# A third PSUM bank for the maximum scores of cross attention, and other moments for four loads

**Profile.** One profiled execution on the slowest core, in us unless ns is written; L12 is line 12 of the kernel. 1 busy time (PEld: TensorE's weight loads), 2 busy tenths in 40 slices (PEclk: granted clock), 3 DMA queues, 4 the chain that ended last, 5 costly groups with the idle time before them and its releaser, 6 DMA issues.

```text
span 1011.9 us, 15606 instructions
## 1 busy us (share of the span) xinstructions
PE 960.2 (95%) x5904; PEld 797.7 (79%) x5904; DVE 579.8 (57%) x1005; ACT 435.1 (43%) x843; POOL 319.1 (32%) x276
## 2 busy tenths in 40 slices
PE   6997999998899999999999999999999988999998
PEld 4886999987778878878887887887887775778886
DVE  5663334236766766766776776776766744333331
ACT  3432223131455565555565565565555533511000
POOL 1200000300243553553453454354354343700000
PEclk9997999999999999999999999999999998999999
DMA  6748687572325425425415415515527666386642
GB/s 189 221 117 195 219 254 258 194 194 65 77 75 115 114 60 130 115 50 140 115 43 143 119 39 135 122 49 127 121 57 197 177 181 205 116 243 189 210 142 84
DMA packets 112794, 141.60 MB, mean 140 GB/s; under 512 B 30688, under 2 KB 90208, under 8 KB 112720
## 3 DMA queue, kind: packets, MB, share of 16 engines
q1 hardware_dynamic: 109552, 129.07, 47.7%
q10 hardware_dynamic: 3168, 11.54, 3.1%
HBM read 95.98 MB, written 38.21 MB: 133 GB/s over the span
## 4 chain that ended last, share of the span: by engine, by line
PE 79%; DVE 10%; DMA 3%; ACT 3%; issue 3%; SPq 2%; POOL 0%; ACTq 0%; DVEq 0%; POOLq 0%
PE ps L753 12%; PE ps L754 11%; PE ps L755 11%; PE ps L944 8%; PE ps L959 7%; PE ps L932 7%; PE ps L895 5%; PE ps L897 4%; PE ps L838 4%; PE ps L899 4%; DVE maxima L1312 4%; DVE k_stack L1236 3%; PE ps L995 2%; DMA inv_tile<-inv_scratch 1%; PE ps L793 1%
## 5 line engine op out<-in xcount | busy, mean ns | idle before, releaser
L1312 DVE TENSOR_REDUCE maxima<-ps 112x1 f32<-112x375 f32 x512 | 269.3, 542 | 82.2 <-PE ps L944 73.8
L1121 ACT ACTIVATE probs<-ps 125x448 f32<-125x448 f32 x384 | 209.0, 545 | 174.2 <-PE ps L932 173.2
L735 POOL TENSOR_TENSOR prob_sum<-probs 125x448 f32<-125x448 f32 x128 | 145.6, 1154 | 345.9 <-ACT probs L1121 344.5
L944 PE MATMUL ps<-k_stack,q_stack 96*112 96x376 f32 x512 | 183.8, 359 | 24.6 <-DVE maxima L1312 19.6
L741 POOL TENSOR_TENSOR prob_sum<-prob_sum,probs 125x448 f32<-125x448 f32 x128 | 147.3, 1158 | 31.9 <-ACT probs L1121 30.1
L932 PE MATMUL ps<-q_stack,k_stack 97*125 97x448 f32 x384 | 144.0, 375 | 0.0
L944 PEld LDWEIGHTS ps<-k_stack,q_stack 96*112 96x112 f32 x512 | 90.8, 177 | 47.9 <-DVE maxima L1312 40.3
L895 PE MATMUL ps<-wv_hi,ct_hi 128*125 128x256 f32 x384 | 111.7, 291 | 0.0
L899 PE MATMUL ps<-wv_hi,ct_lo 128*125 128x256 f32 x384 | 108.7, 283 | 0.0
L897 PE MATMUL ps<-wv_lo,ct_hi 128*125 128x256 f32 x384 | 108.6, 283 | 0.0
L1230 DVE TENSOR_TENSOR ct_lo<-ps,ct_hi 128x375 fp32r<-128x375 f32 x128 | 70.2, 549 | 55.3 <-ACT ct_hi L1055 55.3
(11 more groups left out here) (85 smaller groups left out, 1471.3 us busy)
## 6 DMA issues: line engine op xcount, KB each, us to landing
ctx_in<-in_ctx_dram SPq DMA_DIRECT2D x16, 1344.0 KB
q_stack<-q_scratch SPq DMA_DIRECT2D x96, 224.0 KB, 4.4
x_in<-in_x_dram SPq DMA_DIRECT2D x8, 896.0 KB, 9.2
q_scratch<-q_out_hi SPq DMA_DIRECT2D x16, 448.0 KB, 3.3
q_scratch<-q_out_lo SPq DMA_DIRECT2D x16, 448.0 KB, 4.2
attn_scratch<-attn SPq DMA_DIRECT2D x32, 224.0 KB, 4.4
attn_rows<-attn_scratch SPq DMA_DIRECT2D x14, 512.0 KB, 5.0
inv_tile<-inv_scratch SPq DMA_DIRECT2D x56, 128.0 KB, 5.5
```

What stands on the lines that cost most here:

```text
L944: mm = pe.matmul(ps[0:NQ, NAT + i % 2, 0:NTE], qst[nxt][0:STK, g, rr * NQ:(rr + 1) * NQ], kst[nxt][0:STK, g, :], start=True, stop=True)
L1121: act.activation(probs[:, c, j, :], ps[0:TR, score_bank(i), 0:QH], ACT.Exp, scale=SM).then_inc(exp_done, 1)
L1312: dve.tensor_reduce(maxima[:, h, i:i + 1], ps[0:NQ, NAT + i % 2, 0:NT], AX.X, ALU.max).then_inc(max_done, 1)
```

**Old kernel.**

| what | before |
|---|---|
| time, median of three runs | 1009.2 us |
| the profiled execution: its time, its span | 1013.88 us, 1011.9 us |
| busy: TensorE, VectorE, ScalarE, GpSimd | 960.2, 579.8, 435.1, 319.1 us |
| TensorE waits for maxima (line 1312 frees line 944), whole span | 19.6 us in 23 waits, longest 3.4 |
| of these from 250 to 285, 285 to 780, 780 to 1012 us | 3.2, 6.8, 8.5 us |
| TensorE waits for the placed A of the output weight, 70 to 120 us | 7.2 us, one wait |
| VectorE waits for the load of that A | 13.1 us, one wait |
| mean of the natural-score matmul (line 944), from 400 to 700 us | 355 ns (median 337) |

**Computes.**

```python
def lora(x, W, A, B): return x @ W + 2.0 * (x @ A @ B)
q = lora(x, Wq, Aq, Bq)            # 16 x 112 x 1024 -> 32 heads of 32
k = lora(ctx, Wk, Ak, Bk)          # 16 x 375 x 1024 -> 8 heads of 32
v = lora(ctx, Wv, Av, Bv)
scores = q @ k.T / sqrt(32)        # each key head serves 4 query heads
out = x + lora(softmax(scores) @ v, Wo, Ao, Bo)
```

**Patch.** In key halves (h = 1) of batches before B-2 the natural scores rotate over three banks, the third being VB, where the values stood, after they have been copied out. The maxima of a half are turned into bank NAT + h instead of NAT, and in halves with keys M stands at 0.825 of the half's order instead of 0.805, behind P (0.815). SyncE loads the A and B of the output weight before the last query store of group 0 instead of after that store and the first context load, and issues the first context load in query group 2. The eight left blocks of the output weight are loaded one per step in steps 4 to 11 instead of all in step 13. The attention rows and reciprocals of output tile 0 are loaded in step 13 instead of at the start of step 14, the rows of tile 1 at the start of step 14 instead of in its second half; the reciprocals of tile 1 stay in that half. VectorE's and ScalarE's work on tile 1 moves from 0.25 and 0.3 of its half to 0.35 and 0.4.

```diff
--- before.py
+++ after.py
@@ -65,6 +65,7 @@
 O_TURN = (1, 2)
 O_FOLDS = {(1, 4): 0, (1, 6): 1, (2, 0): 2, (2, 2): 3, (2, 4): 4, (2, 6): 5, (3, 0): 6, (3, 2): 7}
 WO_KEEP = 7
+LEFT_FROM = 4
 
 
 
@@ -80,6 +81,8 @@
     + [(f"{kind}1", j, 0.82) for kind in "EF" for j in range(JH)],
     key=lambda item: item[2])
 
+LATE_M = 0.825
+
 
 COST = {"S": QH, "P": 16 * QH, "N": NTE, "M": 2 * NQ, "V": 3 * KVW, "T": 2 * NT, "K": 2.7 * NTE,
         "O": 3 * BANK}
@@ -87,7 +90,7 @@
 
 
 
-EXTRA = {"U": [("X", 0, 0.35), ("Y", 0, 0.5)], "O0": [("X", 1, 0.25), ("Y", 1, 0.3)],
+EXTRA = {"U": [("X", 0, 0.35), ("Y", 0, 0.5)], "O0": [("X", 1, 0.35), ("Y", 1, 0.4)],
          "O1": [("X", 2, 0.2), ("Y", 2, 0.6)], "O2": [("X", 3, 0.2), ("Y", 3, 0.45)]}
 
 
@@ -112,6 +115,8 @@
     need = {"S": "A", "P": "A", "D": "D", "A": "D", "I": "G", "J": "G", "N": "N", "M": "N",
             "E0": "K", "F0": "K", "E1": "K", "F1": "K"}
     plan = [item for item in PLAN if need[item[0]] in has]
+    if "K" in has:
+        plan = [item if item[0] != "M" else ("M", 0, LATE_M) for item in plan]
     plan = sorted(plan + [item for name in EXTRA if name in has for item in EXTRA[name]], key=lambda item: item[2])
     order, at = [], 0
     total = sum(COST.get(piece[0], 0) for piece in dense + plan)
@@ -133,6 +138,11 @@
 
 def score_bank(i):
     return DEN if i in S_IN_DEN else STB
+
+
+def natural_banks(b, h):
+
+    return (NAT, NAT + 1, VB) if h == 1 and b < B - 2 else (NAT, NAT + 1)
 
 
 def at_least(eng, sem, n):
@@ -417,7 +427,7 @@
             for pair in range((B - 4) // 2):
                 step(pair, 1, full)
                 step(pair, 2, full)
-            step(B // 2 - 2, 1, (full[0] | {"L"}, (full[1] | {"L"}) - {"C"}))
+            step(B // 2 - 2, 1, (full[0] | {"L"}, full[1] - {"C"}))
             step(B // 2 - 1, 0, ({"A", "D", "V", "N", "U"}, {"A", "D", "G", "N", "O0"}))
             step(B // 2 - 1, 1, ({"A", "D", "O1"}, {"A", "D", "G", "O2"}))
 
@@ -548,14 +558,15 @@
             load_ab(2)
             for n in range(2):
                 load_raw(2, n)
-            for n in range(QS // 2, QS):
-                store_q(0, n)
-            load_ctx(0)
+            store_q(0, QS - 2)
             load_ab(W_O)
+            store_q(0, QS - 1)
             for n in range(2):
                 load_raw(W_O, n)
             for g in range(1, GROUPS - 1):
                 next_x(g)
+                if g == GROUPS - 2:
+                    load_ctx(0)
                 for n in range(QS):
                     rows_q(g, n)
             for n in range(QS - 1):
@@ -605,6 +616,10 @@
                                  ).then_inc(inv_in[par], 16)
 
             def load_attn(t):
+                load_rows(t)
+                load_inv(t, t % 2)
+
+            def load_rows(t):
 
                 last = min((t * P + P - 1) // NQ + 1, B)
                 for h in range(HALVES):
@@ -612,7 +627,6 @@
                 sp.wait_ge(inv_stored, 16 * last)
                 at_least(sp, at_lo_set, t - 1)
                 sp.dma_start(at_raw[t % 2][:, :, :], at_scr[:, :, t * P:(t + 1) * P]).then_inc(at_in[t % 2], 16)
-                load_inv(t, t % 2)
 
             def load_left(k):
 
@@ -630,10 +644,6 @@
             def step(pair, off, has):
                 b = 2 * pair + off
                 for h in range(HALVES):
-                    if "U" in has[h]:
-                        load_attn(0)
-                        sp.wait_ge(k_done, 2 * B)
-                        load_right(0)
                     for kind, i, k in half_order(h, has[h]):
                         if kind == "A":
                             store_attn(b - 1 + h, 1 - h)
@@ -657,12 +667,19 @@
                             sp.dma_start(qst[(off + 1) % 2][STK:STM, h * JH:(h + 1) * JH, :].bitcast(F32)
                                          .rearrange("p j (r q) -> p (j r) q", r=RH),
                                          neg_max[:, h, :].bitcast(F32)).then_inc(m_in[h], 16)
-                        elif kind == "S" and i % 3 == 2 and "L" in has[h]:
-                            sp.wait_ge(st_done, NS * (2 * b + h) + i + 1)
-                            load_left(h * KC // 2 + i // 3)
+                        elif kind == "S" and i == 5 and h == 0 and LEFT_FROM <= b < LEFT_FROM + KC:
+                            load_left(b - LEFT_FROM)
+                        elif kind == "S" and i == 5 and "L" in has[h]:
+                            load_rows(0)
+                            load_inv(0, 0)
+                        elif kind == "S" and i == 0 and "U" in has[h]:
+                            sp.wait_ge(ct_turned, B * KC)
+                            load_rows(1)
+                            sp.wait_ge(k_done, 2 * B)
+                            load_right(0)
                         elif kind == "S" and i == 0 and "O0" in has[h]:
                             sp.wait_ge(v_done, 2 * B)
-                            load_attn(1)
+                            load_inv(1, 1)
                             load_residual(sp, 0)
                             load_right(1)
                             load_attn(2)
@@ -933,20 +950,24 @@
                                       qst[cur][0:STM, g, :], start=True, stop=True).then_inc(st_done, 1)
                         elif kind == "N":
 
-
+                            banks = natural_banks(b, h)
                             if i == 0:
                                 pe.wait_ge(q_in[h][nxt], 48 * (pair + (off + 1) // 2 + 1))
                                 pe.wait_ge(k_in[h][nxt], 16 * (pair + (off + 1) // 2 + 1))
                                 pe.wait_ge(k_lo_set, JH * (m + 1))
+                            if len(banks) == 3 and i == 2:
+                                pe.wait_ge(v_set, 2 * (b + 1) + 2)
+                            if i == 1 - h:
                                 at_least(pe, m_neg, m)
-                            at_least(pe, max_done, NN * m + i - 1)
+                            if m > 0 or i >= len(banks):
+                                at_least(pe, max_done, NN * m + i + 1 - len(banks))
                             g, rr = h * JH + i // RH, i % RH
-                            mm = pe.matmul(ps[0:NQ, NAT + i % 2, 0:NTE], qst[nxt][0:STK, g, rr * NQ:(rr + 1) * NQ],
+                            mm = pe.matmul(ps[0:NQ, banks[i % len(banks)], 0:NTE], qst[nxt][0:STK, g, rr * NQ:(rr + 1) * NQ],
                                            kst[nxt][0:STK, g, :], start=True, stop=True)
                             mm.then_inc(nat_done, 1)
                         elif kind == "M":
                             pe.wait_ge(max_done, NN * (m + 1))
-                            pe.transpose(ps[0:JH * RH, NAT, 0:NQ], maxima[:, h, :], ident[0:NQ, 0:NQ]
+                            pe.transpose(ps[0:JH * RH, NAT + h, 0:NQ], maxima[:, h, :], ident[0:NQ, 0:NQ]
                                          ).then_inc(m_turned, 1)
                         elif kind == "P":
 
@@ -1125,7 +1146,7 @@
                         elif kind == "M":
                             act.wait_ge(m_turned, m + 1)
                             at_least(act, m_in[h], 16 * (b + 1))
-                            act.activation(neg_max[:, h, :], ps[0:JH * RH, NAT, 0:NQ], ACT.Copy, scale=-1.0
+                            act.activation(neg_max[:, h, :], ps[0:JH * RH, NAT + h, 0:NQ], ACT.Copy, scale=-1.0
                                            ).then_inc(m_neg, 1)
                         elif kind == "Y":
                             split(i)
@@ -1309,7 +1330,8 @@
                             k_lo(b + 2, int(kind == "F1"), i)
                         elif kind == "N":
                             dve.wait_ge(nat_done, NN * m + i + 1)
-                            dve.tensor_reduce(maxima[:, h, i:i + 1], ps[0:NQ, NAT + i % 2, 0:NT], AX.X,
+                            banks = natural_banks(b, h)
+                            dve.tensor_reduce(maxima[:, h, i:i + 1], ps[0:NQ, banks[i % len(banks)], 0:NT], AX.X,
                                               ALU.max).then_inc(max_done, 1)
                         elif kind == "I":
                             invert(b - 1)
```

**Estimate beforehand.** The prediction took TensorE as the bound in the steady part. It summed 8 (early hole) + 8 (late hole) + 5 (third bank) + 1 (key halves at the start) = 22 us off, giving 987 us, range 979 to 998.

**Effect.** New time over old: 0.9653, so faster.

| what | before | after |
|---|---|---|
| median time | 1009.49 us (4 runs, 1008.78 to 1012.67) | 975.4 us (4 runs, 971.95 to 976.85) |
| ratio, 95% interval | | 0.9653 [0.9627, 0.9678] |
| profiled execution: time, span, mean granted clock | 1013.88, 1011.9 us, 0.987 | 971.95, 969.9 us, 0.996 |

The kernel is 34 us faster by the medians. The profiled pair shows 42.0 us, since the profiled execution of before lies 4.4 us above its median and that of after is the fastest of its four; the trace is therefore read for where the time went, and the medians for how much.

A forecast was written before the change was run, and what follows sets the result against it.

The forecast's parts named there:

- TensorE hardly rests: Steady part, 285 to 780 us: TensorE is the bound and loses only 6.8 us in 13 waits of natural-score matmuls for reductions.
- the bank was given 5 us: Key halves of the steady part: a third bank for natural scores, with shorter stalls at weight loads, saves 5 us.
- the later transposition: Key halves of the steady part: turning the maxima later in the order gives almost nothing.
- The early hole: 88 to 100 us, output weight's A waiting for a small load behind the context load: reordering these loads takes 8 us off.
- The strongest case against the change: Last folds of the output weight: the moved context load holds up raw blocks, holes open twice, steady gain fails; 1016 us.
- The late holes: 815 to 845 us, VectorE waiting 7.0 us for reciprocals of the first two output tiles: moved loads take 8 us off.
- waits for maxima that stay: First two output tiles: one or two of the waits stay, since the third bank is not used there.
- The first key halves: Key halves at the start of the kernel: they give 1 us.

**Why the prediction was wrong in size.**

The kernel took 975.4 us; forecast were 987, with 979 at the low end. The direction and the places were right, and one term of the sum failed.

**Main cause of the 34 us.** More than half comes from the halves that make keys, where the third bank and the late transposition of the maxima (the turn) together free TensorE from VectorE's pace. Near the end of such a half VectorE alternates reductions with the low parts of the keys and ends one reduction per 1.17 us. With two banks the scores wait for these reductions; with the maxima turned ahead of the product with the values, that product waits for the last of them. With both changed, the last reduction ends 1.2 us after the product has begun, and the turn, now behind that product, finds it done: TensorE has no wait for a reduction left in the steady part. It is worth 1.66 us in each of 14 key halves: 23.2 us in the profiled pair. Runs show it: with the new load times and neither of the two the kernel took 998.95 us, with the bank alone 994.19, with the late turn alone 995.1, with both 975.4, which is 23.6 less than with neither. The loads bring the rest: alone they gave a ratio of 0.9866 [0.9834, 0.9898].

**The step that failed: "TensorE hardly rests" in the steady part, so the bank was given 5 us and the later transposition "almost nothing".** It measured 23.2. The forecast took the loss from the waits that left TensorE idle, 6.8 us in 13 waits. But matmuls overlap, and their ends are modelled: a wait that makes a matmul start 0.37 us behind the one before it instead of 0.17 leaves no idle time in the profile, as the earlier one is shown as running for 0.34. What such waits cost is read from the starts: 4.05 us for a stretch of matmuls of a key half before, 2.59 after. From the first P to the 28th TensorE was shown idle for 9.7 us before and for none after, so 13.5 of the 23.2 us stood inside its busy time. The other half of the error was to price the bank and the turn one by one. The turn's own waits had left TensorE idle for 0.9 us in all before, because the last natural score had already waited; take that wait away and it appears at the turn. With the bank alone the turn waited 15.6 us in 13 times.

**What would have shown it.** The trace of before had the loss in the waits of the weight loads (PEld). A weight load of a score is shown for 0.17 us and its matmul for 0.33 to 0.43, so idle time of the loads shows waits that the overlapping matmuls cover. From 285 to 780 us, at the natural scores and at the turn:

```profile
PEld ps L944 <- DVE maxima L1312: 22.4, 65, 0.9
PEld ps L949 <- DVE maxima L1312: 5.8, 13, 0.5
```

These are 28.2 us, of which 23.2 came back; the forecast read the matmuls' 6.8. After, neither line has a wait for maxima there. With the third bank alone the scores' row is gone and the turn's has grown (285 to 765 us):

```profile
PEld ps L968 <- DVE maxima L1332: 19.6, 13, 1.5
```

The second sign is the busy time of TensorE, of the weight loads and of the others in the steady part before (from 280 to 780 us):

```profile
280.00:780.00 500.00, 491.00 (x3457) 400.23 (x3456) 350.27 (x662) 290.18 (x599) 235.79 (x209) 1.00 0.43 103
```

and after (280 to 745):

```profile
280.00:745.00 465.00, 465.00 (x3361) 393.40 (x3360) 341.31 (x645) 279.79 (x581) 230.47 (x204) 1.00 0.48 117
```

Matmuls fill 98% of it before and all of it after, a rise of 2%. Weight loads go from 80 to 85%, a rise of 6%. A step of the kernel went from 38.49 to 36.84 us, so 4.5% more steps fit into the same time. The Trainium skill says on its first page, Trainium Kernel Development and Optimization, under Performance Expectations, that matmul busy time is a bad metric since matmuls are pipelined, and that the busy share of weight loads is a good one; these two rows agree, though the weight loads rose by somewhat more than the steps. The Trainium skill's page Perfetto Trace Analysis, under Optimization Strategy, says that one gap repeating on the engine that should be saturated can mean too little SBUF or PSUM for the next tile. Here that was so, but only half of it: the third bank without the late turn saved 3.1 us of 23.4.

**The early hole: right.** Forecast were 8 us off, of 9.2 that were counted there. The wait for the output weight's A, 7.2 us, and the half-speed matmuls behind it gave 9.9 us in the profiled pair, and 1.8 came back where the context load now stands, among the last folds: about 8 net. The three other traces with the new loads show the same 9.9 against that of before, and the one with the old loads shows nothing there. The strongest case against the change, holes around that load like the early one, came in this small form. That the context load itself makes it was not told apart from the other moved loads.

**The late holes: 5.7 us of the 8 forecast.** VectorE's waits for the reciprocals of the first two output tiles, 7.0 us, are gone. Forecast were waits for maxima that stay; one wait stayed, but it is a new one, at the second output tile, whose work the change had put later in the order: its rows meet their reciprocals at 795.50 us, pass through ScalarE and VectorE, and the matmul that needs them starts at 799.35 after 3.9 us idle and finds a granted clock of 0.57. The last reciprocals had landed at 793.42, so with these loads an earlier place in the order could have started this work at most 2.1 us sooner; none was tried. The moves of the small load and of the context load were not told apart.

**What else stands in the profiled pair.** By 76 us, ahead of the first wait that the change touches, the pair differs by 1.6 us, 1.5 of it from a clock of 0.72 from 70 to 76 us in the trace of before; that is not the change. The wait at the first natural score differs by 1.8 us between the pair (4.3 and 2.5), but it was 4.7 us with two banks, the late turn and the new loads, 2.8 with the new loads alone, and 2.7 with the bank and the turn under the old loads, so it follows neither set of changes. The first key halves gave 1.6, which is the change (forecast 1). Together: 1.6 + 9.9 - 1.8 + 1.8 + 1.6 + 23.2 + 5.7 = 42.0 us. Without the 3.4 that are not the change 38.6 are left. By the medians the loads alone gave 12.5 us and the bank and the turn alone 23.9, 36.4 together, and the whole change 34.1. What makes up these differences is not shown by the traces, which are of single executions.

**What to carry to other kernels.**

Where matmuls overlap, read a wait's cost from the spacing of their starts, or from the waits and the busy share of the weight loads, not from the waits of the matmuls: here 6.8 us of these stood for 23. Where several instructions of one in-order engine wait for the same slow engine, the first wait hides the others; free one and the next one takes the time, so price them together, and look for the last point that waits for the slow engine at all. A compute step moved later to dodge a load needs a look at who waits for its result.

**What had not been expected of the hardware.**

The granted clock fell to its lower level in one trace of six at 70 us (0.72 in the mean from 70 to 76 us, with TensorE busy for 5.78 of these 6 us); in the other five traces it stayed at 1.00 there. In the four us before, TensorE had been busy for 2.19 us in that trace, and for 1.98 to 2.14 in the others. The wait at the first natural score, at one and the same place of the program, ranged from 2.5 to 4.7 us over six traces, whatever the loads before it. These two alone put 3.4 us between the profiled executions of before and after.
